# Transposes on float32r views in a transformer block with expert routing

### What does this kernel compute?

```python
x = x + conv_ref(_ln_c(x), Wq, bq, Wk, bk, Wv, bv, Wo, bo)
    # q, k, v = projections; attn = softmax(q k^T / sqrt(d)); out = attn v; out = Wo out + bo
t = _to_tokens(x)
t = t + ffn_ref(_ln_t(t), gate_weight, w1, b1, w2, b2)
    # affinity = softmax(x gate_weight) turned to experts x tokens; top_k(affinity, 128)
    # x_in = the chosen tokens; h = gelu(x_in w1 + b1); x_e = h w2 + b2
    # out[chosen] += gating * x_e
```

### What does the change do?

A helper issues the transposes with output, data and identity viewed as float32r. So that tiles written as float32 can be read as float32r, the tensors are allocated with a second name of that type at the same place. The identity is now made as float32r, from zeros put into another tile. The two transposes at the choice of each half (L1180, L1181, L1755, L1756) keep float32. The data, the number and the order of the instructions stay.

```diff
+def turned_bits(nc, out, in_, ident):
+
+    return nc.tensor.transpose(out.bitcast(F32R), in_.bitcast(F32R), ident.bitcast(F32R))
...
+        def words_and(name, shape):
+
+            with nc.sbuf_tensor(name + "_words", shape, F32R) as words:
+                pass
+            return words, sb(name, shape)
...
-        prob = sb("prob", [P, 2, N])
+        prob_words, prob = words_and("prob", [P, 2, N])
...
                 for m in range(4):
-                    last_t = nc.tensor.transpose(ring[:, k % 2, m * P:(m + 1) * P],
-                                                 prob[:, u % 2, (4 * c + m) * P:(4 * c + m + 1) * P], ident)
+                    last_t = turned_bits(nc, ring[:, k % 2, m * P:(m + 1) * P],
+                                         prob_words[:, u % 2, (4 * c + m) * P:(4 * c + m + 1) * P], ident)
...
-        ident = ctx.enter_context(nc.sbuf_tensor("ident", [P, P], F32))
+        ident = ctx.enter_context(nc.sbuf_tensor("ident", [P, P], F32R))
...
                 for c in range(KC):
-                    last = nc.tensor.transpose(xr[:, j % 2, c * P:(c + 1) * P], xg[:, x, j, c * P:(c + 1) * P],
-                                               ident)
+                    last = turned_bits(nc, xr[:, j % 2, c * P:(c + 1) * P], xg[:, x, j, c * P:(c + 1) * P], ident)
```

More of the change, by code:

```diff
@@ L123, in attention @@
 def attention(nc, x, wT, b_row, b_col, gate, out, n2_dram, aff_dram, ident, halves, best_a, pos_a,
-              xt, V, PT, w1, w2, idx, gates):
+              xt, xt_words, V, PT, w1, w2, idx, gates):
     wqk_dram, wv_dram = split_weights_dram(nc)
@@ L154, in attention, with res_words @@
             "p h (k c) -> p h k c", k=KC)
-        oT = sb("oT", [P, KC, N])
-        spare = sb("spare", [P, 2, C])
+        oT_words, oT = words_and("oT", [P, KC, N])
+        spare_words, spare = words_and("spare", [P, 2, C])
         def res(i):
             return oT[:, i // 2, (i % 2) * C:(i % 2) * C + C] if i < 6 else spare[:, i - 6, :]
+        def res_words(i):
+            return oT_words[:, i // 2, (i % 2) * C:(i % 2) * C + C] if i < 6 else spare_words[:, i - 6, :]
         affT = oT[0:E, KC - 1, :]
@@ L173, in attention @@
         rsum = sb("rsum", [P, UNITS])
-        rinv = sb("rinv", [P, UNITS])
+        rinv_words, rinv = words_and("rinv", [P, UNITS])
         ones = sb("ones", [P, 1])
@@ L183, in attention @@
         lg = sb("lg", [P, NT, E])
-        aff = sb("aff", [P, NT, E])
+        aff_words, aff = words_and("aff", [P, NT, E])
         gmax = sb("gmax", [P, NT])
@@ L985, in turn_norm @@
                 for c in range(KC):
-                    last_t = nc.tensor.transpose(ring[:, k % 2, c * P:(c + 1) * P], xt[:, i, c * P:(c + 1) * P], ident)
+                    last_t = turned_bits(nc, ring[:, k % 2, c * P:(c + 1) * P], xt_words[:, i, c * P:(c + 1) * P], ident)
                 last_t.then_inc(ring_filled, 1)
@@ L1040, in turn_affinities @@
                     for i in range(4):
-                        last_t = nc.tensor.transpose(O[0:E, 1 - h, i * P:(i + 1) * P], aff[:, 4 * h + i, :], ident)
+                        last_t = turned_bits(nc, O[0:E, 1 - h, i * P:(i + 1) * P], aff_words[:, 4 * h + i, :], ident)
                     last_t.then_inc(affT_filled, 1)
@@ L1087, in inverse_sums @@
                     for j in range(2):
-                        last_t = nc.tensor.transpose(O[:, m % 2, QC + j * P:QC + (j + 1) * P],
-                                                     rinv[:, 2 * m + j:2 * m + j + 1].broadcast_to([P, P]), ident)
+                        last_t = turned_bits(nc, O[:, m % 2, QC + j * P:QC + (j + 1) * P],
+                                             rinv_words[:, 2 * m + j:2 * m + j + 1].broadcast_to([P, P]), ident)
                     last_t.then_inc(pv_done, 1)
@@ L1170, in turn_n2 @@
                     for c in range(KC):
-                        last_t = nc.tensor.transpose(S4[:, 2 + i % 2, c * P:(c + 1) * P],
-                                                     res(i)[:, c * P:(c + 1) * P], ident)
+                        last_t = turned_bits(nc, S4[:, 2 + i % 2, c * P:(c + 1) * P],
+                                             res_words(i)[:, c * P:(c + 1) * P], ident)
                     last_t.then_inc(n2_filled, 1)
@@ L1220, in program @@
         pos_a = ctx.enter_context(nc.sbuf_tensor("pos_a", [P, CAP], U32))
+        with nc.sbuf_tensor("xt_words", [P, NT, C], F32R) as xt_words:
+            pass
         xt = ctx.enter_context(nc.sbuf_tensor("xt", [P, NT, C], F32))
@@ L1228, in _ @@
             def _(pool):
-                nc.gpsimd.memset(ident[:, :], 0.0).then_inc(ident_made, 1)
+                nc.gpsimd.memset(halves[:, 0:P], 0.0).then_inc(ident_made, 1)
                 pool.wait_ge(ident_made, 1)
-                nc.gpsimd.affine_select(out=ident[:, :], in_=ident[:, :], compare_op=ALU.not_equal, fill=1.0,
+                nc.gpsimd.affine_select(out=ident[:, :], in_=halves[:, 0:P], compare_op=ALU.not_equal, fill=1.0,
                                         base=0, pattern=[[-1, P]], channel_multiplier=1).then_inc(ident_made, 1)
                 pool.wait_ge(ident_made, 2)
-        attention(nc, x, wT, b_row, b_col, gate, out, n2, aff, ident[:, :], halves[:, :], best_a[:, :], pos_a[:, :],
-                  xt, V, PT, w1, w2, idx[:, :], gates[:, :])
+        attention(nc, x, wT, b_row, b_col, gate, out, n2, aff, ident[:, :].bitcast(F32), halves[:, :], best_a[:, :], pos_a[:, :],
+                  xt, xt_words, V, PT, w1, w2, idx[:, :], gates[:, :])
         experts(nc, aff, w1, w2, b1, b2, out.rearrange("b n c -> (b n) c"), n2.rearrange("b n c -> (b n) c"),
-                ident[:, :], idx[:, :], gates[:, :], xt, V, PT)
+                ident[:, :].bitcast(F32), idx[:, :], gates[:, :], xt, V, PT)
 def experts(nc, aff_dram, w1, w2, b1, b2, out_rows, n2_rows, ident, idx, gates, xt, V, PT):
```

### What did one profiled run look like?

The page is one execution under the profiler, slowest core; times in us unless marked ns, Lnnn a source line. Parts: engine busy times, 40 slices in busy tenths (PEclk is TensorE's granted clock), DMA queues, the critical chain, the costliest instruction groups (busy, mean ns, idle before and its releaser), DMA issues. The chain is left out here.

```text
span 3146.2 us, 49509 instructions
## 1 busy us (share of the span) xinstructions
PE 3052.1 (97%) x18052; PEld 2648.7 (84%) x18052; DVE 2279.3 (72%) x3547; ACT 1853.2 (59%) x3353; POOL 1115.9 (35%) x1127
## 2 busy tenths in 40 slices
PE   6999999999999999999999999999988999999998
PEld 5988889888889888898888888888877788888886
DVE  6878688678768786886887788878856555555653
ACT  4876678477747766784777487567843333333332
POOL 2225123412512252234125132512455443444443
PEclk9999999999999999999999999999979999999999
DMA  7112221321131232213212312312134566566564
GB/s 241 38 58 101 75 61 46 117 75 38 55 118 62 61 108 69 65 51 115 69 38 66 129 40 65 111 58 65 38 125 94 117 149 142 126 147 143 123 147 60
DMA packets 121619, 283.66 MB, mean 90 GB/s; under 512 B 22464, under 2 KB 30656, under 8 KB 110656
## 3 DMA queue, kind: packets, MB, share of 16 engines
q1 hardware_dynamic: 92736, 213.72, 20.8%
q0 software_dynamic: 28672, 67.13, 11.6%
HBM read 173.08 MB, written 74.15 MB: 79 GB/s over the span
## 5 line engine op out<-in xcount | busy, mean ns | idle before, releaser
L905 DVE TENSOR_TENSOR PT<-ring,PT 128x512 fp32r<-128x512 f32 x1024 | 676.7, 686 | 167.0 <-ACT PT L598 149.2
L598 ACT ACTIVATE PT<-ring 128x512 fp32r<-128x512 f32 x1024 | 582.9, 598 | 177.5 <-PE ring L1032 95.3
L1074 PE MATMUL O<-PT,V 128*128 128x256 f32 x4096 | 673.3, 289 | 0.0
L830 DVE TENSOR_REDUCE nmax<-S 128x1 f32<-128x1024 f32 x512 | 619.2, 1210 | 32.7 <-PE S L1021 32.7
L1032 PE MATMUL ring<-ident,prob 128*128 128x128 f32 x4096 | 614.1, 273 | 19.3 <-DVE PT L905 16.6
L1074 PEld LDWEIGHTS O<-PT,V 128*128 128x128 f32 x4096 | 575.6, 189 | 40.1
L1021 PE MATMUL S<-kd,qs 128*128 128x512 f32 x2048 | 597.8, 413 | 10.3 <-ACT prob L589 8.5
L589 ACT ACTIVATE prob<-S,nmax 128x1024 f32<-128x1024 f32 x512 | 571.5, 1116 | 44.2 <-DVE nmax L830 44.2
L510 POOL COPY oS<-oHL 64x256 f32<-64x256 f32 x256 | 100.7, 393 | 1268.7 <-ACT oHL L655 1263.4
L1032 PEld LDWEIGHTS ring<-ident,prob 128*128 128x128 f32 x4096 | 465.0, 139 | 58.4 <-issue 47.4
L1021 PEld LDWEIGHTS S<-kd,qs 128*128 128x128 f32 x2048 | 346.4, 189 | 60.7 <-ACT prob L589 14.7
(11 more groups left out here) (156 smaller groups left out, 4086.2 us busy)
## 6 DMA issues: line engine op xcount, KB each, us to landing
kd<-kd SPq DMA_DIRECT2D x128, 256.0 KB, 3.7
xt<-w_dram SPq DMA_DIRECT2D x32, 1024.0 KB, 7.9
wqk<-wqk_split SPq DMA_DIRECT2D x24, 1024.0 KB, 4.7
xt<-x_dram SPq DMA_DIRECT2D x16, 1024.0 KB, 7.5
Rs<-rinv_rows SPq DMA_DIRECT2D x56, 256.0 KB, 3.4
PT<-wv_split SPq DMA_DIRECT2D x7, 2048.0 KB, 8.2
oT<-x_dram SPq DMA_DIRECT2D x24, 512.0 KB, 3.5
out_dram<-oT SPq DMA_DIRECT2D x48, 256.0 KB, 8.3
```

Of the source, the lines that this page charges most:

```text
L598: nc.scalar.activation(PT[:, 0, u // 2 % 2, 4 * c:4 * c + 4, u % 2 * P:u % 2 * P + P], ring[:, k % 2, :].rearrange("p (m q) -> p m q", m=4 ...
L830: nc.vector.tensor_reduce(nmax[:, s:s + 1], S[:, s % 2, :], AX.X, ALU.max, negate=True).then_inc(max_done, 1)
L905: nc.vector.tensor_tensor(PT[:, 1, here[0], here[1], here[2]], ring[:, k % 2, :].rearrange("p (m q) -> p m q", m=4), PT[:, 0, here[0], her ...
L1074: last_mm = nc.tensor.matmul(O[:, m % 2, 0:QC], V[:, t, head // 2, 2 * (head % 2):2 * (head % 2) + 2, :].rearrange("p h d -> p (h d)"), PT ...
```

### What were the times without the change?

| what | value |
|---|---|
| median of 3 runs | 3159.68 us (3153.47 to 3160.54) |
| the profiled execution, span from first to last instruction | 3146.2 us |
| mean granted clock of TensorE | 0.990 |
| PE busy | 3052.1 us, 97% |
| PEld busy (weight loads, overlapping PE) | 2648.7 us, 84% |
| DVE busy | 2279.3 us, 72% |
| ACT busy | 1853.2 us, 59% |
| PE transposes of probabilities, L1032 | x4096, 614.1 us |
| PE transposes of gathered rows, L1716 | x512, 74.9 us |
| other PE transposes the change touches (L986, L1171, L1088, L1041) | x640, 104.0 us |

### Faster or slower?

New time over old: 0.9903, so faster.

The changed kernel takes 3128.76 us in the median of four runs (3127.19 to 3130.02) against 3159.89 us: a ratio of 0.9903, 95% interval 0.9884 to 0.9922. It is faster by 31 us, less than a third of the 105 us forecast.

What follows compares the result with a forecast made beforehand. The prediction took TensorE to bound the kernel nearly everywhere, with VectorE the next limit in attention. From 3160 us it took 77 us for attention and 31 us for the other transposes: 3052, rounded to 3055 us, range 2990 to 3166 us.

Steps and rivals of the forecast that it cites:

- TensorE bounds the kernel: Nearly everywhere in the kernel TensorE is the limit, busy for 97% of the span, with hardly a wait in steady attention.
- A float32r transpose saves up to 36 ns: Each transpose on TensorE: starts 0.109 us apart fall to at most 73 ns, the column rate of a float32r score matmul.
- VectorE becomes the next limit: Attention units of 2.73 us: VectorE needs 2.53 us, so 0.15 us of TensorE's 0.29 us is counted, 77 us over 512.
- The other 1,152 transposes give 31 us: Expert stage, norms and affinities, where VectorE has slack: three quarters of 36 ns saved per transpose, 31 us in all.
- the loops' term: Attention: 0.15 us saved in each of 512 units, 77 us in all.
- The case of no change: All changed transposes: weight load sets the 0.109 us spacing under both types, time stays 3160 us; chance 0.20 for within 0.2%.
- The slower case: 5,248 transposes inherit 50 ns of longer float32r weight load unhidden: 262 us more, 3422 us; chance 0.17 for slower by over 0.2%.

### Why was the prediction right in its direction and wrong in its size?

The forecast was 3055 us, 105 us faster; measured were 3128.76 us, 31 us faster. The time lies in the range given, the gain is under half of the forecast.

**The main cause of the measured outcome.** The float32r type shortens the attention loops, the experts and the edge after the last image together by 44.3 + 8.8 + 2.2 = 55.3 us in the two profiled executions. The seven inner image edges, where the rows for the gate are transposed between small gate matmuls, take 34.2 us back, because TensorE's granted clock falls from 2.4 to 1.2 GHz there. And the loops' part is small because a float32r transpose in a stream waits for weight loads, 86 ns apart. With only the 256 transposes of rows for the gate put back to float32 the kernel took 3096.18 us, 33 us less than with the full change; with only these 256 in float32r and the 4,992 others in float32 it took 3188.08 us, 29 us more than before the change.

**TensorE bounds the kernel.** Right: making its transposes shorter shortened the kernel, and it stays 97% busy.

**A float32r transpose saves up to 36 ns, the spacing going from 109 to 73 ns.** The figure came out (0.073 us between starts of a group of four), but by luck: it is the mean of two gaps of 60 and 65 ns and one of 85 ns, and no column rate of the matmul. The step from it to the loop failed. Spacing inside a group counts three gaps and leaves out what the group does to its successor. The right measure is the cycle of a group, from its first weight load to the first load of the next group: 0.426 us before, 0.363 us after, 16 ns per transpose and not 36. The matmul is no longer what a transpose waits for; the loads, 86 ns apart for 128 columns, are. With 64 columns loaded instead of 128, which leaves out half of the transposed probabilities, the cycle fell to 0.283 us and the kernel to 3073.53 us. The Trainium skill, on the page "TensorE: Matmul & The Clock Gate", in the section "LDWEIGHTS (loading the stationary operand)", says that a load's time goes with the columns loaded, 1 / 1.2 ns for each; for 128 columns that gives an estimate of 107 ns. These runs agree that the columns count; the time between loads measured here is 86 ns, and that decides.

**VectorE becomes the next limit at 2.53 us per unit, so 0.15 us per unit and 77 us can be had.** A unit is 128 query rows of one head, with eight transposes. Wrong as the reason: the median unit stopped at 2.62 us, and with the shorter loads it went on to 2.50 us with VectorE's work as it was. The loads set the limit first. VectorE had a small part: TensorE's waits for it in the loops rose from 18.0 to 22.3 us. The term was mis-sized: the loops, with 470 of the 512 units, gave 44.3 us, not 77. Only 408 units have the steady form that was counted, and their mean gain was 0.093 us, not 0.15.

**The other 1,152 transposes give 31 us.** Mis-sized too. The 512 in the expert stage were counted at 27 ns each, 14 us, and the stage gave 8.8 us. Another 320 stand in the loops, inside their 44.3 us. The last 320, for the gate and the affinities, stand at the image edges: the edge after the last image gave 2.2 us, and at the seven inner ones the fall of the clock took back more than they gave.

**No term stood for the clock.** The sum took the 2.4 GHz of the kernel before for granted. At the inner edges the float32 transposes between the small gate matmuls held it there in the profiled execution before, and the change removed them. This was left out altogether, +34.2 us, about as much as the loops' term was too large by. The fall itself costs more: with the gate transposes back in float32, five edges kept the clock and took 25.7 us each, so the 219.5 us of the seven edges with the full change are an estimated 40 us more than seven such edges.

**The case of no change, the weight load setting the 0.109 us under both types.** It did not come. The affinities' float32 transposes start 109 ns apart too, and they load 16 columns only, so the 0.109 us was the matmul's. The load became the limit with the new type, at 86 ns.

**The slower case, 50 ns more for a longer weight load.** It did not come: the record of a transpose's load stayed at 141 ns, 139 before. That a load could become the limit without getting longer was missed.

The profiled execution before is one at the short end: its span is 3146.2 us at a mean clock of 0.990, and 13 other runs of the same kernel have spans from 3147.0 us at 0.990 to 3167.3 us at 0.984. The profiled pair thus differs by 21.1 us and the medians by 31.1 us. Of those 13 runs, the one of median time spans 3157.4 us at 0.986. That the longer ones lose the clock at single inner edges even with float32 transposes, as two of seven edges did when the gate transposes were float32 again, is likely, but no trace shows it.

### What carries over to other kernels?

Measure a pipelined operation by the cycle of its group, from its first weight load to the next group's first, not by the spacing of starts inside it: what gets faster may only hand the wait to the loads. Before a stretch of small matmuls is made lighter, look at the granted clock there and at what keeps it up; a fall to half speed shows as a fully busy TensorE with fewer instructions per window. A change applied everywhere should be tried site by site: here 5% of the transposes took back about half of what the other 95% gained (63 us without them, 31 us with them).

### What did the runs show of the hardware that was not expected?

**How fast a float32r transpose can be.** The affinities' transposes load only 16 columns as weights and move 128. Before, then after, in the timeline of the edge:

```profile
647.76 1.04 PE L1041 MATMUL O<-ident,aff 128*16 128x128 f32 x8
```

```profile
644.14 0.64 PE L50 MATMUL O<-ident,aff_words 128*16 128x128 f32 x8
```

The starts of the matmuls lie 109 ns apart in float32 and 60 ns in float32r (medians of the traces). So the float32 matmul needs some 109 ns for 128 columns, with 16 columns loaded as with 128, and the float32r one 60 ns; with a load of 128 columns ahead of each, the loads' 86 ns apply.

**The clock depends on the type of a few transposes.** Doubling the float32r gate transposes did not hold the clock (3150.75 us, all seven edges at the lower level for a while), four float32 ones between the same gate matmuls did at five of seven edges, and at seven of seven in the profiled execution before the change. They did not raise it: at the edge after the last image, in the kernel before, it fell in a pause of TensorE of 3.86 us and stayed at the lower level through all rounds with float32 transposes. What about the float32 transposes holds it, and why it failed at two edges, stays open.
